# A two-layer graph attention kernel: the order of values, scores, attention output and query/key tiles within a slot

### What does this kernel compute?

```python
def gnn(x, Wqkv, bqkv, Wproj, bproj, adj):
    qkv = (x @ Wqkv + bqkv).reshape(b, n, 3, h, dh)
    q, k, v = ...                                   # each (b, h, n, dh)
    mask = adj + jnp.eye(n) > 0
    scores = jnp.einsum('bhnd,bhmd->bhnm', q, k) / sqrt(dh)
    scores = jnp.where(mask, scores, finfo.min)
    attn = softmax(scores)
    y = jnp.einsum('bhnm,bhmd->bhnd', attn, v)      # back to (b, n, e)
    return y @ Wproj + bproj
x = layernorm(x + gnn(x, *layer0, adj))
x = layernorm(x + gnn(x, *layer1, adj))
```

### What does the change do?

No instruction is added or taken away; three engines get another order within a slot.

- TensorE: the values come first, ahead of the tiles of `QKA`; the transposition of the next input comes ahead of the tile of `QKM`; the scores always come behind the attention output (before, only at p = 2).
- ScalarE: the `xt_h` copy comes first in the slot, ahead of the evictions of tiles; except at p = 2 the tiles of `QKA` are evicted behind the `y_h` copy.
- VectorE: the row sum and its exchange (four copies) now always come ahead of `xt_l`, the addition and the reciprocal behind it. Before, all of this stood behind `xt_l` at p = 0, 1 and 3, and ahead of it at p = 2.

```diff
@@ -462,15 +462,7 @@
                       lambda r: xt_h[par][:, r, tok], lambda r: xt_l[par][:, r, tok],
                       lambda r: wv_h[:, r, :], lambda r: wv_l[:, r, :]).then_inc(v_done, 1)
 
-            def slot(s):
-                next_tiles(s, QKA[s.p])
-
-                if s.k == 0:
-                    pe.wait_ge(wv_low, 2 * s.layer + 2)
-                if not v_ahead(s, 0):
-                    values(s, 0)
-                next_tiles(s, QKM[s.p])
-
+            def next_x(s):
                 if s.has(AHEAD) and s.pair(AHEAD)[0] > 0:
                     pe.wait_ge(ident_in, LOADED)
                     pe.wait_ge(x_loaded[s.k % 4], s.ring(AHEAD, 4))
@@ -478,10 +470,14 @@
                     pe.wait_ge(z_ready, s.count(0) + Z_CREDIT)
                     transpose_x(s.k % 4)
 
-
-                late = bool(QKM[s.p])
-                if not late:
-                    next_scores(s)
+            def slot(s):
+                if s.k == 0:
+                    pe.wait_ge(wv_low, 2 * s.layer + 2)
+                if not v_ahead(s, 0):
+                    values(s, 0)
+                next_tiles(s, QKA[s.p])
+                next_x(s)
+                next_tiles(s, QKM[s.p])
                 pe.wait_ge(v_kept, s.count(1) + V_CREDIT)
                 pe.wait_ge(pt_ready, s.count(1))
                 pe.wait_ge(yl_kept, s.count(0) + YL_CREDIT)
@@ -496,8 +492,7 @@
                                                     p_t[rows, place(g, hh), :],
                                                     start=True, stop=True)
                 last.then_inc(pv_done, 1)
-                if late:
-                    next_scores(s)
+                next_scores(s)
                 next_tiles(s, QKB[s.p])
                 if s.has(1) and v_ahead(s, 1):
                     values(s, 1)
@@ -602,26 +597,26 @@
 
             def slot(s):
                 switch = s.fixed and s.j == LOOPS and s.layer + 1 < LAYERS
-                keep_tiles(s, QKA[s.p])
-                keep_tiles(s, QKM[s.p])
-                if switch and s.k == GROUP - 2:
-
-                    act.wait_ge(qk_done, TILES * PAIRS // GROUP * (s.layer + 1))
-                    split_w(s.layer + 1, K0)
-                    split_w(s.layer + 1, K1)
                 if s.has(AHEAD):
                     keep_next_xh(s)
                 if switch and s.k == UNROLL - 1:
                     act.wait_ge(v_done, PAIRS * (s.layer + 1))
                     split_w(s.layer + 1, V0)
                     split_w(s.layer + 1, V1)
+                if QKM[s.p]:
+                    keep_tiles(s, QKA[s.p] + QKM[s.p])
+                    if switch and s.k == GROUP - 2:
+                        act.wait_ge(qk_done, TILES * PAIRS // GROUP * (s.layer + 1))
+                        split_w(s.layer + 1, K0)
+                        split_w(s.layer + 1, K1)
                 act.wait_ge(pv_done, s.count(1))
                 nc.scalar.copy(by_graph(y_h), y_of(ps_y)).then_inc(yh_kept, 1)
                 if switch and s.k == GROUP - 1:
                     split_w(s.layer + 1, Q0)
                 if switch and s.k == GROUP:
                     split_w(s.layer + 1, Q1)
-                keep_tiles(s, QKB[s.p])
+                if not QKM[s.p]:
+                    keep_tiles(s, QKA[s.p] + QKB[s.p])
                 if s.has(2):
 
                     act.wait_ge(shifted, s.count(3))
@@ -639,9 +634,6 @@
                     o = qd ^ 1
                     last = nc.vector.tensor_copy(red_x[Q * qd:Q * qd + Q, :], red[Q * o:Q * o + Q, :])
                 last.then_inc(dve_step, 1)
-                dve.wait_ge(dve_step, steps + 2)
-                nc.vector.tensor_tensor(row_sum[:], red[:], red_x[:], ALU.add).then_inc(dve_step, 1)
-                dve.wait_ge(dve_step, steps + 3)
 
             def add_mask():
                 nc.vector.tensor_tensor(t_s[:].rearrange("p (h c) -> p h c", h=H),
@@ -658,10 +650,16 @@
                 nc.vector.tensor_tensor(t, t, row_max[:].unsqueeze(2).to_broadcast([P, H, NODES]),
                                         ALU.subtract).then_inc(shifted, 1)
 
-            def invert_sum(b, steps):
+            def sum_rows(b, steps):
 
                 nc.vector.reduce_sum(red[:], e_s[b][:].rearrange("p (c m) -> p c m", m=Q), axis=AX.X).then_inc(dve_step, 1)
                 across_halves(steps)
+
+            def invert_sum(steps):
+
+                dve.wait_ge(dve_step, steps + 2)
+                nc.vector.tensor_tensor(row_sum[:], red[:], red_x[:], ALU.add).then_inc(dve_step, 1)
+                dve.wait_ge(dve_step, steps + 3)
                 nc.vector.reciprocal(row_inv[:], row_sum[:]).then_inc(inv_ready, 1)
 
             def transpose_p(b):
@@ -713,7 +711,8 @@
                 low_part(0, piece).then_inc(wp_low, 1)
             dve.wait_ge(bias_in, 2 * LAYERS * LOADED)
             dve.wait_ge(exp_done, 1)
-            invert_sum(0, 1)
+            sum_rows(0, 1)
+            invert_sum(1)
             dve.wait_ge(s_done, 2)
             add_mask()
             subtract_max(2, SOFTMAX_STEPS)
@@ -735,14 +734,13 @@
                 steps = s.count(1, SOFTMAX_STEPS) + 1
                 if not v_ahead(s, 0):
                     keep_v(s, 0)
-                if s.has(1) and QKM[s.p]:
+                if s.has(1):
                     dve.wait_ge(exp_done, s.count(2))
-                    invert_sum(1 - b, steps)
+                    sum_rows(1 - b, steps)
                 if s.has(AHEAD):
                     keep_next_xl(s)
-                if s.has(1) and not QKM[s.p]:
-                    dve.wait_ge(exp_done, s.count(2))
-                    invert_sum(1 - b, steps)
+                if s.has(1):
+                    invert_sum(steps)
                 dve.wait_ge(yh_kept, s.count(1))
                 nc.vector.tensor_tensor(by_graph(y_l), y_of(ps_y), by_graph(y_h).bitcast(FP32),
                                         ALU.subtract).then_inc(yl_kept, 1)
```

### What did one profiled run look like?

How to read it: one execution, slowest core, us unless ns; L and a number is a source line. 1 busy time by engine, 2 the same in 40 slices (tenths; PEclk the granted TensorE clock), 3 DMA queues, 4 the chain that set the end, 5 groups by cost and what they waited for, 6 DMA issues and landing times.

```text
span 1945.4 us, 55526 instructions
## 1 busy us (share of the span) xinstructions
PE 1786.8 (92%) x22784; PEld 1418.1 (73%) x22784; DVE 1382.8 (71%) x2196; ACT 1072.0 (55%) x1681; POOL 663.3 (34%) x784
## 2 busy tenths in 40 slices
PE   6889989999899998999898999999999999999996
PEld 5677777777777777777676777777777777777774
DVE  3677776777767677777776767777767777767676
ACT  4555555555456555555655555555565655655643
POOL 2233333333333333332544333333333333333334
PEclk9899999999999999999999999999999999999998
DMA  5011111111111111122221111111111111121111
GB/s 181 26 58 51 50 60 57 50 51 56 60 51 50 52 65 50 50 66 83 72 72 61 50 53 64 51 60 56 51 57 61 50 66 51 50 67 51 45 40 44
DMA packets 67072, 113.80 MB, mean 58 GB/s; under 512 B 8864, under 2 KB 17184, under 8 KB 66848
## 3 DMA queue, kind: packets, MB, share of 16 engines
q1 hardware_dynamic: 66848, 110.27, 17.3%
HBM read 76.69 MB, written 33.55 MB: 57 GB/s over the span
## 4 chain that ended last, share of the span: by engine, by line
PE 59%; DVE 19%; ACT 14%; issue 6%; DMA 1%; SPq 1%; POOL 0%; POOLq 0%; ACTq 0%; DVEq 0%
PE ps_qk L380 11%; ACT e_s L544 11%; PE ps_qk L381 10%; PE ps_qk L382 10%; PE ps_zt L380 4%; PE ps_zt L382 4%; PE ps_zt L381 4%; PE ps_v L382 4%; PE ps_v L381 4%; PE ps_v L380 4%; DVE row_max L656 3%; DVE t_s L658 3%; DVE t_s L647 3%; DVE xt_l L672 3%; ACT xt_h L532 3%
## 5 line engine op out<-in xcount | busy, mean ns | idle before, releaser
L544 ACT ACTIVATE e_s<-t_s 32x512 f32<-32x512 f32 x1024 | 644.0, 629 | 351.1 <-DVE t_s L658 340.7
L380 PE MATMUL ps_qk<-xt_h,wqk_l 128*128 128x512 f32 x1024 | 430.9, 421 | 78.1 <-DVE xt_l L672 70.6
L381 PE MATMUL ps_qk<-xt_l,wqk_h 128*128 128x512 f32 x1024 | 418.6, 409 | 0.0
L382 PE MATMUL ps_qk<-xt_h,wqk_h 128*128 128x512 f32 x1024 | 418.1, 408 | 0.0
L774 POOL TENSOR_TENSOR e_s<-e_s,row_inv 128x1024 f32<-128x1024 f32 x128 | 245.3, 1916 | 402.7 <-DVE row_inv L665 402.7
L524 ACT ACTIVATE k_x<-ps_qk,b_kx,half 128x512 f32<-128x512 f32 x256 | 185.2, 775 | 256.6 <-PE ps_qk L382 254.4
L380 PEld LDWEIGHTS ps_qk<-xt_h,wqk_l 128*128 128x128 f32 x1024 | 201.5, 197 | 132.2 <-issue 68.3
L813 POOL TENSOR_SCALAR var_eps<-mean_var 128x1 f32<-128x1 f32 x128 | 29.6, 231 | 783.7 <-DVE mean_var L766 783.7
L730 DVE TENSOR_TENSOR v_s<-ps_v,b_v 128x512 f32<-128x512 f32 x128 | 87.5, 684 | 272.3 <-PE ps_v L382 272.3
L380 PE MATMUL ps_zt<-wp_h,y_l 128*128 128x512 f32 x512 | 218.5, 427 | 61.3 <-DVE y_l L747 52.2
L382 PEld LDWEIGHTS ps_qk<-xt_h,wqk_h 128*128 128x128 f32 x1024 | 201.6, 197 | 50.2
(11 more groups left out here) (48 smaller groups left out, 2459.8 us busy)
## 6 DMA issues: line engine op xcount, KB each, us to landing
x_in<-x_t SPq DMA_DIRECT2D x64, 256.0 KB, 3.3
x_res<-x SPq DMA_DIRECT2D x64, 256.0 KB, 2.9
hidden<-z_out SPq DMA_DIRECT2D x64, 256.0 KB, 2.1
x_in<-hidden SPq DMA_DIRECT2D x64, 256.0 KB, 2.8
x_res<-hidden SPq DMA_DIRECT2D x64, 256.0 KB, 2.9
out<-z_out SPq DMA_DIRECT2D x64, 256.0 KB, 2.1
w_stage<-wqkv SPq DMA_DIRECT2D x12, 512.0 KB, 5.8
w_stage<-wproj SPq DMA_DIRECT2D x4, 512.0 KB, 5.0
```

The source lines that it names most:

```text
L380: nc.tensor.matmul(ps, lhs_l(t), rhs_h(t), start=(t == 0), stop=False)
L381: nc.tensor.matmul(ps, lhs_h(t), rhs_l(t), start=False, stop=False)
L382: last = nc.tensor.matmul(ps, lhs_h(t), rhs_h(t), start=False, stop=(t == KT - 1))
L544: last = nc.scalar.activation(e[r_m:r_m + Q, :, nh, :], t[r_n:r_n + Q, :, mh, :], ACT.Exp, scale=SCALE)
```

### How fast was the old version?

| | before |
|---|---|
| time, median of 3 runs | 1944.53 us (1944.43 to 1947.05) |
| profiled execution, its time | 1947.16 us |
| its span, mean granted TensorE clock | 1945.4 us, 0.965 |
| busy: PE matmul | 1786.8 us (92%) |
| busy: VectorE (DVE) | 1382.8 us (71%) |
| busy: ScalarE (ACT) | 1072.0 us (55%) |
| busy: GpSimd (POOL) | 663.3 us (34%) |
| chain that ended last | PE 59%, DVE 19%, ACT 14%, issue 6% |

### What did the forecast say?

TensorE was taken to bound the kernel. From 1944.5 us, +19 (second layer's edge), -14 (`y_l` waits) and +11 (half clock) gave about 1960 us, range 1930 to 1988.

### Faster or slower?

Change in run time: +0.26%.

| | before | after |
|---|---|---|
| time, median of 20 runs each | 1945.24 us (1939.82 to 1948.16) | 1951.26 us (1941.78 to 1956.64) |
| ratio of after to before, 95% interval | | 1.0026 (1.0014 to 1.0039) |
| profiled execution, its time | 1947.16 us | 1953.70 us |
| span, mean granted TensorE clock | 1945.4 us, 0.965 | 1951.9 us, 0.967 |

What follows compares the result with a forecast made beforehand.

Steps and rivals of the forecast that it cites:

- The main cause: Second layer's edge: row sum and four copies ahead of `xt_l` move it out 1.2 us a group, +19 us.
- The rival of TensorE's order: Scores behind the attention output at p = 3: put back ahead, edge 0.8 to 1.3 us earlier, 1910 to 1925 us.
- what comes off: TensorE before projections at p = 1: about 19 `y_l` waits of 0.8 us go, -14 us.
- The first layer's edge: First tile of the next group, first layer: stays, softmax 1.3 us earlier against `xt_l` about 1.35 us later.
- The saving inside the groups: Projections at p = 1: the `y_l` waits beyond one per group go, about 19 of 0.8 us, -14 us.
- The clock term: Matmuls after edges: six to ten more edges of 31 fall to half clock, about +11 us, more at worst.
- The way to the other side: First layer: `xt_h` and tile eviction leave the mask-to-mask loop, saving 2.5 us a group, 40 us; 1924 us; faster 0.27.

### Why was the prediction right in sign and too high in size?

Forecast were 1960 us and "slower"; measured was slower, by 6 us instead of 15.5 (ratio 1.0026, interval 1.0014 to 1.0039, which reaches below the 0.2% that the prediction had set apart as no change). In what follows a group is four slots, p = 0 to 3, and the edge is the first tile of the next group's queries and keys, which TensorE issues at p = 3 and which waits for the `xt_l` of that slot, the low part of input rows that VectorE makes. It is measured from the end of the scores of p = 2. Half clock is a granted clock of 0.5, with matmuls 0.43 us apart instead of 0.23.

**The main cause is the one forecast.** At p = 3 the row sum and its four copies stand ahead of `xt_l`. In the second layer exp's end to `xt_l`'s end grew from 1.33 to 2.74 us, and the edge came 11.81 instead of 10.55 us behind the scores: +1.26 us, where +1.2 were forecast. With `xt_l` put ahead of the row sum again at p = 3 alone the changed kernel took 1892.7 us instead of 1951.3. So this one position costs 59 us, and the rest of the change gains some 54 us against the kernel before (1946.65 to 1892.67, 2.8%). With VectorE's whole order put back the kernel took 1893.5 us, so the 54 us come from TensorE's and ScalarE's new order together; which of the two has what share was not measured.

**The rival of TensorE's order fell.** By it the scores behind the attention output at p = 3 would cost the edge. With the scores put back ahead of the attention output there the edge stayed at 11.81 us and the time rose to 1962.7 us.

**The step that failed is what comes off.** The sum added 19 us for the second layer's edge and 11 for the clock, 30 in all, and the second layer became 33 us longer. It took off 14 us, all for waits of projections on `y_l`; measured, 27 us came off: 19 in the first layer, 6 at the start of the kernel and 2 at its end. The first layer's edge stood in the sum as unchanged, and start and end did not stand in it at all. At the start, time at half clock fell from 17 to 10 us, which is some 3 of the 6 us; the rest is open.

**The first layer's edge was mis-sized.** The prediction let it stay where it was: 1.3 us from an earlier softmax against 1.35 us of later `xt_l`. The earlier softmax came as said: the mask starts 0.06 us after the scores of p = 2 instead of 1.47, and exp ends 1.40 us earlier. But `xt_l` lost only 0.92 us against exp's end, since before, it was itself slow there (1.15 us, below); after, it takes 0.69. The edge came in by 0.5 us a group, 7 us over the layer's 14 groups away from its ends.

**The saving inside the groups was smaller than forecast, and half of it has another reason.** Forecast were 14 us from `y_l` waits at p = 1. The waits at p = 1 of the first layer went, but they were 0.4 us each, not 0.8, and the second layer had none. In a group of the first layer without half clock behind its edge, the time from the edge to the next scores of p = 2 fell from 46.0 to 45.3 us. So 0.4 of these 0.7 us are the waits; the rest lies in small pieces over the other matmuls, and its cause is open. Over the 14 groups that is 10 us; with the 7 us of the edge, and about 4 us for 8 us less at half clock behind the edges, it makes up the first layer's gain.

**The clock term came out near its size, in part by luck.** Forecast were six to ten more edges at half clock, +11 us. At the prediction's own price of 2.8 us an edge these are 17 to 28 us, not 11. Measured in the 28 groups away from the ends of the layers, matmuls at 0.43 us followed 24 edges instead of 14, all 14 of the second layer instead of 6; but 19 of the 24 had 4 to 8 such matmuls, not 14. Nor was the idle time in one piece of 4 to 5 us at the edge, as the prediction had it: 0.8 us in the second layer and 1.3 in the first came ahead of the attention output, which waits for the values, and 2.7 at the edge. In the second layer time at half clock went from 31 to 65 us. Of the rise 28 us lie behind the edges, about 14 us of work; with 14 x 1.26 = 18 us that is 32 us, beside the 33 measured. In the first layer it fell from 82 to 51 us, but 23 of these 31 us had lain ahead of the edge: six of the 14 groups had spent 3.4 us of half clock on the projection of p = 2, behind a 1.6 us wait for `y_l`, in front of an edge that VectorE set anyway. This time was free: the edge came 12.31 us after the scores with it and 12.29 us without. The sum over the run, 138 to 132 us, shows nothing of all this: where the slow matmuls lie decides what they cost.

**The way to the other side** (a 1924 us kernel, since the loop through softmax and `y_l` sets the pace of the first layer) gave 19 us in the first layer as the change stands, not 40. But with `xt_l` put ahead of the row sum again at p = 3 the first layer took 915 us instead of 966, with its edge 10.89 us after the scores instead of 12.30. So the gain was there, 51 us of which a part is half clock that went with the wait, and the one position held most of it back.

### What carries over to other kernels?

When an engine that runs in order feeds two consumers, ask at each slot which of them the bottleneck waits for next, and place the instruction there; a reordering that is harmless in three slots of four can cost more in the fourth than all the rest gains. Measure such an edge from a fixed event of the bottleneck to the instruction that waited, in both traces: it is steady to a few hundredths of a microsecond, and it showed a gain and a loss that nearly cancelled in the total. If a change moves the total by 0.3%, compare it by stage before calling it small.

### What did the runs show of the hardware?

**Two engines reading SBUF.** In the first layer `xt_l` has two inputs in SBUF and takes 0.69 us by itself. At p = 2 before it took 1.70 us in every group. VectorE there, before:

```profile
515.48 0.35 DVE L665 RECIPROCAL row_inv<-row_sum 128x32 f32<-128x32 f32 x1
516.67 1.70 DVE L672 TENSOR_TENSOR xt_l<-x_in,xt_h 128x512 fp32r<-128x512 f32 x1 [0.84 <-ACT xt_h L532]
518.29 0.68 DVE L747 TENSOR_TENSOR y_l<-ps_y,y_h 128x512 fp32r<-128x512 f32 x1
518.89 1.21 DVE L647 TENSOR_TENSOR t_s<-ps_s,mask 128x1024 f32<-128x1024 f32 x1
```

GpSimd at the same time, also before:

```profile
515.91 1.91 POOL L774 TENSOR_TENSOR e_s<-e_s,row_inv 128x1024 f32<-128x1024 f32 x1 [1.91 <-DVE row_inv L665]
```

GpSimd's multiplication ends at 517.82, and `xt_l` 0.55 us later; alone it would have ended at 517.36. After, with the reciprocal behind `xt_l` and `xt_h` early in the slot, the two no longer meet:

```profile
441.07 0.69 DVE L670 TENSOR_TENSOR xt_l<-x_in,xt_h 128x512 fp32r<-128x512 f32 x1
...
444.84 0.69 DVE L745 TENSOR_TENSOR y_l<-ps_y,y_h 128x512 fp32r<-128x512 f32 x1 [2.59 <-ACT y_h L613]
```

The 1.15 us at p = 3 before lie beside GpSimd's bias addition in the same way, and there too `xt_l` ends 0.55 us after it. In the second layer `xt_l` reads one input from PSUM and takes 0.69 us in every slot, also where GpSimd's multiplication runs beside it from start to end. The Trainium skill, "SBUF — State Buffer", section "Who interferes with whom", says that a VectorE instruction with two SBUF inputs contends with a GpSimd instruction that reads SBUF, and that one with a single SBUF input, outside the modes that use both ports, doesn't; the trace agrees, with 1.70 and 1.15 us against 0.69. No run here changed this alone.

**The half clock after equal edges.** Waits of the same length, 2.7 us at the edge of the first layer after, were followed by matmuls at 0.43 us in 10 of 14 groups and by none in the other four; in the second layer before, where the edge came 10.55 us after the scores in every group, 6 of 14 were followed by such matmuls. The runs of the kernel after spread over 15 us, with granted clocks from 0.966 to 0.974, the faster runs at the higher clock. The Trainium skill, "TensorE: Matmul & The Clock Gate", Part 1, says of a kernel's first matmuls that the number of slow ones varies from run to run, because the gate isn't in step with the kernel. The spread here agrees with that; no run here shows its cause.
